# Routing of a perceiver layer: the low half of the rows moved from GpSimd to VectorE, and eight index comparisons written as two

### What does this kernel compute?

```python
x = x + _L0_ffn_ref(_layernorm(x, axis=-1), W_gate, W_in, b_in, W_out, b_out)

def _L0_ffn_ref(x, W_gate, W_in, b_in, W_out, b_out):      # x: 512 rows of 512, 8 experts, K = 2
    gate_logits = jnp.einsum('bpd,de->bpe', x, W_gate)
    top_w, top_idx = jax.lax.top_k(gate_logits, K)
    top_w = jax.nn.softmax(top_w, axis=-1)
    combine = jnp.einsum('bpke,bpk->bpe', jax.nn.one_hot(top_idx, E), top_w)
    for e in range(E):
        h = jax.nn.gelu(jnp.einsum('bpd,dm->bpm', x, W_in[e]) + b_in[e], approximate=False)
        out = out + combine[..., e, None] * (jnp.einsum('bpm,md->bpd', h, W_out[e]) + b_out[e])
```

### What was edited?

VectorE instead of GpSimd subtracts `x_hi` from the rows, in two operations of two tiles each, placed ahead of its wait for the gate's logits. ScalarE makes `x_hi` in two halves as well, ahead of its copy of the gate's result. The eight comparisons of the chosen experts' indices (four tiles, two places) become two, whose operands are repeated over the expert axis and over the tiles.

```diff
         @block.gpsimd
-            for t in range(QT):
-                pool.wait_ge(hi_ready, 1)
-                nc.gpsimd.tensor_tensor(r.x_lo[:, t, :], xn[:, t, :], r.x_hi[:, t, :].bitcast(F32), ALU.subtract).then_inc(lo_ready, 1)
...
         @block.scalar
+            for t in range(0, QT, 2):
+                nc.scalar.activation(r.x_hi[:, t:t + 2, :], xn[:, t:t + 2, :], ACT.Copy).then_inc(hi_ready, 1)
             act.wait_ge(gated, 1)
             nc.scalar.activation(gate_t[:, :], gate_rows[0:NX, :], ACT.Copy).then_inc(gate_kept, 1)
-            nc.scalar.activation(r.x_hi[:, :, :], xn[:, :, :], ACT.Copy).then_inc(hi_ready, 1)
...
         @block.vector
+            for t in range(0, QT, 2):
+                dve.wait_ge(hi_ready, t // 2 + 1)
+                nc.vector.tensor_tensor(r.x_lo[:, t:t + 2, :], xn[:, t:t + 2, :], r.x_hi[:, t:t + 2, :].bitcast(F32),
+                                        ALU.subtract).then_inc(lo_ready, 1)
             dve.wait_ge(turned_back, 1)
...
-            for t in range(QT):
-                for place, chosen in enumerate((first, second)):
-                    nc.vector.tensor_scalar(chosen[:, t, :], r.numbers[:, 0:NX], places_f[:, t, place:place + 1], None,
-                                            ALU.is_equal).then_inc(link, 1)
+            numbers = r.numbers[:, 0:NX].rearrange("p (t e) -> p t e", t=1).to_broadcast([P, QT, NX])
+            for place, chosen in enumerate((first, second)):
+                nc.vector.tensor_tensor(chosen[:, :, :], places_f[:, :, place:place + 1].to_broadcast([P, QT, NX]), numbers,
+                                        ALU.is_equal).then_inc(link, QT)
```

### Where does the old version spend its time?

The page is one execution under the profiler, slowest core; times in us unless marked ns, Lnnn a source line. Parts: engine busy times, 40 slices in busy tenths (PEclk is TensorE's granted clock), DMA queues, the critical chain, the costliest instruction groups (busy, mean ns, idle before and its releaser), DMA issues. The chain is left out here.

```text
span 1266.8 us, 22829 instructions
## 1 busy us (share of the span) xinstructions
PE 1229.4 (97%) x9374; PEld 718.5 (57%) x9374; DVE 968.0 (76%) x851; ACT 827.9 (65%) x1086; POOL 146.2 (12%) x124
## 2 busy tenths in 40 slices
PE   8999999999999999999999999998887999999997
PEld 5555555555555555555555555553365777777774
DVE  6567777777877787777777777779666788888884
ACT  4677777767677776776777767666314666666662
POOL 0110100101011010110101101000002311111112
PEclk9999999999999999999999999999998899999999
DMA  6501101011010110101101010003160888777771
GB/s 223 177 2 34 34 1 34 1 34 34 1 34 1 34 35 1 34 1 34 30 5 34 1 34 1 1 2 117 42 227 9 279 278 269 250 269 248 252 248 58
DMA packets 56380, 107.91 MB, mean 85 GB/s; under 512 B 5875, under 2 KB 6003, under 8 KB 56273
## 3 DMA queue, kind: packets, MB, share of 16 engines
q1 hardware_dynamic: 53568, 101.55, 23.5%
q0 software_dynamic: 2720, 5.09, 1.7%
HBM read 95.57 MB, written 12.14 MB: 85 GB/s over the span
## 5 line engine op out<-in xcount | busy, mean ns | idle before, releaser
L532 DVE TENSOR_TENSOR p_sum<-p_sum,as_p 128x2048 f32<-128x2048 f32 x252 | 577.2, 2291 | 182.5 <-ACT as_p L499 181.7
L499 ACT ACTIVATE as_p<-as_s 128x1024 f32<-128x1024 f32 x512 | 496.5, 1023 | 120.8 <-PE as_s L424 120.5
L441 PE MATMUL as_o<-as_p,as_v 128*32 128x512 f32 x2048 | 247.1, 598 | 1.6 <-DVE o_acc L540 1.3
L376 POOL TENSOR_TENSOR as_c_lo<-as_c,as_c_hi 128x512 fp32r<-128x512 f32 x60 | 79.0, 1317 | 706.8 <-ACT as_c_hi L491 706.8
L424 PEld LDWEIGHTS as_s<-as_q_hi,as_k_hi 32*128 32x128 f32 x1024 | 49.2, 181 | 158.7 <-issue 146.1
L424 PE MATMUL as_s<-as_q_hi,as_k_hi 32*128 32x512 f32 x1024 | 129.4, 494 | 3.7 <-ACT as_p L499 3.7
L441 PEld LDWEIGHTS as_o<-as_p,as_v 128*32 128x32 f32 x2048 | 53.0, 109 | 125.0 <-issue 121.0
L424 PE MATMUL as_s<-as_q_lo,as_k_hi 32*128 32x512 f32 x1024 | 104.0, 391 | 0.0
L424 PE MATMUL as_s<-as_q_hi,as_k_lo 32*128 32x512 f32 x1024 | 103.7, 390 | 0.0
L1228 ACT ACTIVATE se_h<-se_ht,se_b_cur 128x128 f32<-128x128 f32 x128 | 36.6, 370 | 79.9 <-PE se_ht L1125 79.9
L483 ACT ACTIVATE as_k_hi<-as_proj,as_bk 128x512 fp32r<-128x512 f32 x63 | 43.6, 691 | 59.2 <-PE as_proj L405 59.1
(11 more groups left out here) (270 smaller groups left out, 1603.5 us busy)
## 6 DMA issues: line engine op xcount, KB each, us to landing
ei_wi<-w_in SPq DMA_DIRECT2D x32, 1024.0 KB, 5.2
ei_wo<-w_out SPq DMA_DIRECT2D x32, 1024.0 KB, 7.3
as_c<-ctx_t SPq DMA_DIRECT2D x16, 1024.0 KB, 5.3
slots_scratch<-as_zeros SPq DMA_DIRECT2D x10, 256.0 KB, 5.8
acc_scratch<-as_zeros SPq DMA_DIRECT2D x10, 256.0 KB, 6.0
pq_w<-xw_in SPq DMA_DIRECT2D x1, 2048.0 KB, 11.5
se_tokens<-slots_scratch SPq DMA_DIRECT2D x7, 256.0 KB, 7.4
x_sb<-x SPq DMA_DIRECT2D x4, 256.0 KB, 3.5
```

What stands on the lines that cost most here:

```text
L376: nc.gpsimd.tensor_tensor(c_lo[b][:, d, :], c[:, d, :], c_hi[b][:, d, :].bitcast(F32), ALU.subtract).then_inc(c_lo_ready, 1)
L441: last = nc.tensor.matmul(o[j * D:(j + 1) * D, :], v[b][:, t, feats], p[step % PR][:, j * NQ:(j + 1) * NQ], start=(t == 0), stop=(t == KT ...
L499: nc.scalar.activation(p[step % PR][:, pair * 2 * NQ:(pair + 1) * 2 * NQ], s[r][:, :], ACT.Exp, scale=SCALE).then_inc(p_ready[step % PR], 1)
L532: nc.vector.tensor_tensor(sums, sums, p[step % PR][:, :], ALU.add).then_inc(p_summed[step % PR], 1)
```

### How fast was the old version?

| what | value |
|---|---|
| median of 3 runs | 1271.11 us (1267.26 to 1273.58) |
| the profiled execution | 1268.58 us, its span 1266.8 us |
| busy in the span | TensorE 97%, VectorE 76%, ScalarE 65%, GpSimd 12% |
| the routing | about 944.9 to 967.0 us of the span |
| `x_lo` on GpSimd (L818), four tiles | from 958.02 us, 4.62 us |
| the experts | from 967.3 us to the end |

### What did the forecast say?

The prediction took the serial routing, whose end VectorE sets, as the bound: 4.3 us there plus 1.9 us from TensorE's clock made 6.2 us off 1271.1 us. It forecast 1265.0 us, between 1261.0 and 1269.0 us.

### Did it help?

Run time went down by 0.53%.

The kernel after took 1264.26 us in the median (1260.99 to 1268.79, 18 runs), the kernel before 1271.30 us in runs beside it (1267.01 to 1274.75, 18 runs). The ratio is 0.9947, with a 95% interval of 0.9936 to 0.9958: by that ratio 6.7 us faster (5.3 to 8.1), while the two medians lie 7.0 us apart. That is 0.53% (0.42 to 0.64%), so the runs do not tell on which side of half a per cent it lies. The profiled execution after took 1268.05 us, with a span of 1266.2 us, almost that of before: it reached the routing 4.0 us later, partly through time at half clock ahead of it (the granted clock was 0.94 between 900 and 940 us, 1.00 before). Each stage is therefore measured from its own start, and the whole time is read from the medians.

A forecast was written before the change was run, and what follows sets the result against it.

The forecast's parts named there:

- The comparisons: In the routing on VectorE: two operations at 0.2 us each replace eight taking 4.89 us, 4.5 us off the path.
- The exponential on ScalarE and the products of the ranks on TensorE: Late in the routing: these end last once the comparisons are short, so 4.3 us is counted instead of 4.5 us.
- The subtractions: On VectorE before the logits: two halves of 1.15 us fit its idle 5.42 us, ending about 0.6 us ahead.
- The clock: TensorE at the next stage's start: 2.4 GHz instead of 1.2 GHz gives back 1.36 us and about 0.5 us; less sure.
- the fillers' term: Six filler products opening the next stage: 2.72 us at half clock, 1.36 us given back at 2.4 GHz.
- The sum: Whole kernel: 4.3 us from the routing plus 1.9 us from the clock, 6.2 us in all.
- The slower outcome: In the experts: slow stretch kept, two more half-clock stretches of some 6 us, 3.2 us lost each; 1273.2 us, chance 0.04.

### Why was the prediction right, and which step was off?

The change made the kernel 6.7 us faster (interval 5.3 to 8.1 us); 1265.0 us was predicted and 1264.26 us measured. The main cause is that GpSimd no longer works beside VectorE's short operations. With the low half moved to VectorE and the eight comparisons left as they were, these took 1.16 us instead of 4.89 us, and the kernel 1264.30 us against 1270.95 us; with GpSimd subtracting again into a tile without a reader they took 3.87 us. Writing eight comparisons as two, with GpSimd still at work, gave a ratio of 0.9988 (0.9972 to 1.0003), no difference that can be told from none.

In what follows, the routing runs from the load of the gate's weights to the first of six filler products on TensorE, with which the experts' stage opens; the granted clock is the share of its full speed at which TensorE ran in a stretch, and half clock is 0.5.

- **The comparisons, predicted 4.5 us off the path: right.** From the logits to the mask it was 4.58 us less (6.61 to 2.03 us). The prediction priced the new form by a copy of the same shape at 0.2 us each and named GpSimd's work only as standing beside the comparisons; it did not separate the two halves of the change. The runs did: in the routing 4.13 us came with the move (22.45 to 18.32 us) and 0.87 us with the merging of the comparisons (18.32 to 17.45 us). In the whole time the merging does not show (1264.30 us without it, 1264.26 us with it).
- **The exponential on ScalarE and the products of the ranks on TensorE would then end last and leave 4.3 us: too cautious.** The routing became 5.0 us shorter. The high half now stands ahead of the gate's copy, so ScalarE loaded its table before it needed it: the exponential was through 1.03 us after the logits began to be copied, 2.82 us before. And the turning of the weights ran at full clock, 0.60 us instead of 1.02 us.
- **The subtractions would hide behind the gate's products: right.** The logits came 11.75 us after the start of the routing in both kernels, and VectorE had 0.65 us to spare where 0.6 us was forecast.
- **The clock would give back 1.36 us in the six fillers and about 0.5 us in the first gather behind them: the fillers' term failed.** The gather gained 0.46 us. The fillers took 2.72 us as before: TensorE no longer stood 4.3 us before the products of the ranks, but it still paused for about a microsecond at the end of the routing, and the granted clock of the next 2 us was 0.52. With five fillers put into that pause, in one execution, the clock stayed at 1.00 and the six fillers took 1.45 us, so the size was right for a pause that the change did not remove.
- **The sum came out all the same, in part by luck.** The profiles show 5.0 us in the routing and 0.46 us in the gather, 5.5 us of the 6.7 us. The forecast's 6.2 us (4.3 us in the routing, 1.36 us in the fillers, about 0.5 us in the gather) held 1.36 us that did not come; a routing 0.7 us shorter than forecast and a higher clock made up for it. The timed executions tell of the rest: each has its mean granted clock, 0.9896 on average for the kernel before (14 runs) and 0.9924 for the kernel after (18 runs). At the same mean clock of 0.991 the kernel before took 1270.12 us (6 runs) and the kernel after 1265.61 us (3 runs), 4.5 us less, about what the logits' way to the mask gained; the other 2.2 us go with the higher clock. The clock is recorded to a thousandth, and a thousandth goes with 0.6 us (1271.97 us at 0.988 before, 4 runs) to 0.9 us (1262.09 us at 0.995 after, 4 runs), so the split is rough. That the shorter wait of TensorE raised the clock is likely, since the half-clock stretch around the end of the routing fell from 6.8 to 3.4 us in the two profiles, but these are one execution each, and in the profiled execution with the low half moved and the eight comparisons kept (1275.52 us) that stretch was longer, about 17 us. How much of the clock's part belongs to the change stays open.
- **The slower outcome, more half-clock stretches in the experts: did not come in the profile after.** The one stretch there before is there after, with the same clocks: 0.94, 0.50, 0.50, 0.50 and 0.86 in five successive stretches of 2 us, from 980 us before and from 978 us after.

The Trainium skill bears on the cause: "GPSIMD Engine Reference", section "Key points", says that GpSimd shares its interfaces to the on-chip memory with VectorE, and that they contend where VectorE's instruction has two inputs from that memory or runs in a mode that uses two ports. The trace agrees for the subtraction on GpSimd: two-input comparisons over 128x32 took 1.09 and 1.12 us beside it and 0.19 us each alone. The conversion of the indices reads one tile and was held up as well; in which mode it ran, no run here shows, nor that this interface is what the operations waited for.

### What carries over to other kernels?

Look for a second engine at work wherever short VectorE instructions take a microsecond: if a longer GpSimd operation runs beside them, its time and not theirs can be the price, as here, and merging them then saves little. Move such work to a moment in which VectorE waits anyway, even onto VectorE itself, and count the gap it must fit into from the trace. Where TensorE waited for that chain, read the granted clock behind it too, up to the last pause before the next stage.

### What did the runs show that was not expected?

- Each of GpSimd's subtractions (1.08 to 1.31 us) held up one VectorE operation until it was about through, whatever that operation's size: 8 elements per partition (1.05 to 1.30 us) or 32 (1.01 to 1.30 us), and 0.80 us where the operation began 0.5 us into the subtraction. Four subtractions cost four operations in the kernel before as in the one with two comparisons.
- Not every operation is held: three searches for the index took 0.16 us each with GpSimd's subtraction beside them, as they do without. The start seems to decide, in one execution each: the conversion took 0.18 us in the kernel before, where it began in the same hundredth of a microsecond as the subtraction (958.02 us), and 1.30 us with two comparisons, where it began a hundredth later.
- The mean granted clock differs from one execution to the next, and the time goes with it: for the kernel after from 1262.09 us at a mean clock of 0.995 (4 runs) to 1268.79 us at 0.987 (one run). One execution's span says little about a change of 0.5%; its stages, each from its own start, say more.
